# Attention with exact top-32 by chunk maxima: repair by quarters, joined normalising, moved short copies, 22 chunks a row

## What was changed

It has four parts.

- The row is cut into 22 chunks instead of 24; all candidate lists shrink in proportion.
- The reciprocal and the multiply that normalise the output run once per four heads on VectorE, not once per head; PSUM's `ps_u` holds all four heads, and TensorE's transposed output goes one step earlier.
- ScalarE's two short copies (`shift`, the row maxima for Exp, and `take_out`, the output) go to the step of four in which it has no Sign pass; `mark` on TensorE waits for `shift` only ahead of its last two matmuls.
- The counts are kept per quarter of a tile (32 rows). `repair` collects up to four flagged quarters, one for each quarter position, from different tiles and redoes them in one turn; each brings its own keys, mask and values. Loads go out from the queues of SyncE and ScalarE, the queries arrive once and are spread over the six terms by a matmul, and GpSimd places the result.

```diff
-        self.CH = 24
+        self.CH = 22
...
             def mark(H, n):
                 u, j = H // HG % 2, H % HG
-                if n == 0:
-                    pe.wait_ge(shifted, H + 1)
                 if H or n:
                     pe.wait_ge(expd, PAIRS * H + n)
...
                         nc.tensor.matmul(ps_e[:, i * S + qt * P:i * S + (qt + 1) * P], side[:, (QT * H + qt) % SIDES, keys],
                                          big[:], start=False, stop=False)
+                if n == 0:
+                    pe.wait_ge(shifted, H + 1)
+                for i in range(2):
+                    keys = slice((2 * n + i) * P, (2 * n + i + 1) * P)
                     mm = nc.tensor.matmul(ps_e[:, i * S:(i + 1) * S], ks[:, u, j, keys], qs[:, u, j, :],
                                           start=False, stop=True)
...
-                    mm = nc.tensor.matmul(ps_c[0:TILES, :], row_of[:, i, :], side[:, T % SIDES, h * 512:(h + 1) * 512],
+                    mm = nc.tensor.matmul(ps_c[0:QUADS * TILES, :], row_of[:, i * QUADS * TILES:(i + 1) * QUADS * TILES], side[:, T % SIDES, h * 512:(h + 1) * 512],
                                           start=(i == 0 and h == 0), stop=(i == TILES - 1 and h == S2 // 512 - 1))
...
             def turn_out(H):
+                I, j = divmod(H, HG)
                 pe.wait_ge(out_sb, H + 1)
-                if H:
-                    pe.wait_ge(normed, H)
+                if I and j == 0:
+                    pe.wait_ge(normed, I)
                 for qt in range(QT):
-                    mm = nc.tensor.matmul(ps_u[:, qt * VW:(qt + 1) * VW], outT[:, H % 2, qt * P:(qt + 1) * P], stack[:],
+                    mm = nc.tensor.matmul(ps_u[:, (j * QT + qt) * VW:(j * QT + qt + 1) * VW], outT[:, H % 2, qt * P:(qt + 1) * P], stack[:],
                                           start=True, stop=True)
...
-                H, n = head_at(s, 15)
+                H, n = head_at(s, 14)
                 if H is not None and n == 0:
                     turn_out(H)
...
-                H, n = head_at(s, 7)
+                H, n = head_at(s, FIRST)
                 if H is not None and n == 0:
                     shift(H)
-                H, n = head_at(s, FIRST)
                 if H is not None:
                     exp(H, n)
-                H, n = head_at(s, 14)
+                H, n = head_at(s, 13)
                 if H is not None and n == 0:
                     take_out(H)
...
-            def invert(H):
-                dve.wait_ge(out_turned, H + 1)
-                nc.vector.reciprocal(rden[:, H % 2, :], ps_u[:, 0:QT * VW].rearrange("p (t c) -> p t c", c=VW)[:, :, DK]
+            def invert(I):
+                dve.wait_ge(out_turned, HG * (I + 1))
+                nc.vector.reciprocal(rden[:, I % 2], ps_u[:].rearrange("p (j t c) -> p j t c", j=HG, c=VW)[:, :, :, DK]
                                      ).then_inc(recip, 1)
...
+            def normalise(I):
+                dve.wait_ge(recip, I + 1)
+                heads = slice(I % G * HG * DK, (I % G + 1) * HG * DK)
+                nc.vector.tensor_tensor(attn[:, I // G * QT:(I // G + 1) * QT, heads].rearrange("p t (j d) -> p t j d", j=HG),
+                                        ps_u[:].rearrange("p (j t c) -> p t j c", j=HG, c=VW)[:, :, :, 0:DK],
+                                        rden[:, I % 2].rearrange("p j t -> p t j").unsqueeze(3).broadcast_to([P, QT, HG, DK]),
+                                        ALU.mult).then_inc(normed, 1)
...
-                    if H is not None and n == 0 and p == 1:
-                        invert(H)
-                    if H is not None and n == 0 and p == 4:
-                        normalise(H)
+                    if H is not None and n == 0 and H % HG == HG - 1 and p == 1:
+                        invert(H // HG)
+                    if H is not None and n == 0 and H % HG == HG - 1 and p == 4:
+                        normalise(H // HG)
...
+        def load_quarter(eng, i, c, loaded):
+            tile = tile_at(eng, i, c)
+            I, t, j = tile // (QT * H) * G + tile // HG % G, tile // H % QT, tile % HG
+            eng.dma_start(qu[:, c, :], scr["q"].rearrange("i (r j) n -> i r j n", j=HG)[I, :, j, bass.ds(t * P + QR * c, QR)]
+                          ).then_inc(loaded, 16)
+            for term, part, n in pl.k_spans:
+                eng.dma_start(k[term * DK:(term + n) * DK, c, :],
+                              scr["k"].rearrange("i (r j) n -> i r j n", j=HG)[I, part * DK:(part + n) * DK, j, :]
+                              ).then_inc(loaded, 16)
+            eng.dma_start(mask[rows_of[c]], io["mask"].rearrange("b (t p) s -> (b t) p s", p=P)
+                          [tile // H, QR * c:QR * (c + 1), :]).then_inc(in_mask, 16)
...
+            def scores(i):
+                take(pe, in_sp, 16 * PARTS)
+                take(pe, in_act, 16 * PARTS)
+                nc.tensor.matmul(ps_q[0:KR, 0:P], spread[:], qu[:].rearrange("r c n -> r (c n)"), start=True, stop=True
+                                 ).then_inc(q_spread, 1)
+                take(pe, q_sb)
                 for h in range(S2 // 512):
-                    mm = nc.tensor.matmul(ps_s[:, h * 512:(h + 1) * 512], q[:], k[:, h * 512:(h + 1) * 512],
-                                          start=True, stop=True)
+                    for c in range(QUADS):
+                        mm = nc.tensor.matmul(ps_s[rows_of[c], h * 512:(h + 1) * 512], q[:, rows_of[c]],
+                                              k[:, c, h * 512:(h + 1) * 512], start=True, stop=True, tile_position=(0, QR * c))
                 mm.then_inc(scored, 1)
...
                 for c in range(KB):
-                    mm = nc.tensor.matmul(ps_o[0:VW, :], v[:, c, :], exT[:, c * P:(c + 1) * P],
+                    mm = nc.tensor.matmul(ps_o[:, 0:QUADS * VW], exT[:, c * P:(c + 1) * P], v[:, :, c, :],
                                           start=(c == 0), stop=(c == KB - 1))
                 mm.then_inc(out_ready, 1)
-                take(pe, out_sb)
-                nc.tensor.transpose(ps_u[:, 0:VW], outT[:], ident[0:VW, 0:VW]).then_inc(out_turned, 1)
...
+            def normalise(i):
+                take(dve, out_ready)
+                dve.sem_inc(v_free, 1)
+                link(V.reciprocal(rden[:], ps_o[:, DK:DK + 1]))
+                take(dve, placed)
+                for c, rows in enumerate(rows_of):
+                    ins = V.tensor_scalar(fixed[rows, :], ps_o[rows, VW * c:VW * c + DK], rden[rows, :], None, ALU.mult)
+                link(ins)
+                dve.sem_inc(fixed_ready, 1)
```

More of the change, by code:

```diff
@@ L41, in __init__ @@
         self.SHIFT = 3
+        self.QUADS = 4
+        self.QR = P // self.QUADS
         self.TILES = self.QT * self.HG
@@ L332, in attend_constants @@
     SHIFT = pl.SHIFT
+    QUADS = pl.QUADS
     ks, vs, ident, identb, big, onesb, floor, stack, blank, row_of = (
@@ L355, in attend_constants @@
     nc.gpsimd.tensor_copy(identb[:], ident[:]).then_inc(consts, 1)
-    for i in range(TILES):
-        nc.gpsimd.memset(row_of[:, i, i:i + 1], 1.0).then_inc(consts, 1)
+    for c in range(QUADS):
+        pool.wait_ge(consts, 10 + c)
+        ends = (c * TILES, c * TILES + (TILES - 1) * (QUADS * TILES + 1) + 1)
+        nc.gpsimd.memset(row_of[pl.QR * c:pl.QR * (c + 1), ends[0]:ends[1]:QUADS * TILES + 1], 1.0).then_inc(consts, 1)
 def attend(nc, pl, io, scr, keep):
@@ L410, in attend @@
         blank = keep["blank"]
-        rden = sb("a_rden", [P, 2, QT])
+        rden = sb("a_rden", [P, 2, HG, QT])
         row_of = keep["row_of"]
@@ L825, in repair @@
     G, TILES, KB, HG, DK, VW, KR, S2, QT = pl.G, pl.TILES, pl.KB, pl.HG, pl.DK, pl.VS, pl.KR, pl.S2, pl.QT
+    QUADS, QR = pl.QUADS, pl.QR
     NT = pl.ITER * TILES
+    KU = 3 * DK
+    PARTS = QUADS // 2 * (1 + len(pl.k_spans))
+    H = pl.H
     attn, lows, nonzero, odd = keep["attn"], keep["lows"], keep["nonzero"], keep["odd"]
@@ L831, in repair @@
         sem = lambda name: ctx.enter_context(nc.semaphore(name))
-        ones = sb("g_ones", [P, 1])
+        blocks = sb("g_blocks", [P, P])
         ident = sb("g_ident", [P, P])
[L835 to L840, removed]
-        total = sb("g_total", [1, 1], I32)
[L842 to L845, removed]
+        spread = sb("g_spread", [KU, KR], BF16)
+        countup = sb("g_countup", [P, NT])
+        flat = sb("g_flat", [P, TILES, pl.ITER])
+        bad = sb("g_bad", [P, NT])
+        mask_bad = sb("g_mask_bad", [P, pl.TT])
+        number = sb("g_number", [P, 1])
+        eight = sb("g_eight", [P, 8])
+        most = sb("g_most", [1, 8])
+        total = sb("g_total", [1, 1], I32)
+        flagged_tiles = sb("g_flagged", [P, NT + 1], I32)
+        qu = sb("g_qu", [KU, QUADS, QR], BF16)
+        q = sb("g_q", [KR, QUADS * QR], BF16)
+        k = sb("g_k", [KR, QUADS, S2], BF16)
+        v = sb("g_v", [P, QUADS, KB, VW])
         mask = sb("g_mask", [P, S2], I32)
@@ L852, in repair @@
```

(190 more changed lines are left out.)

21 lines of the change are left out of this document (7 added, 14 removed).

## The program it belongs to

```python
# B=8, S=512 queries, S2=1024 keys, D=256, H=16 heads, DK=16, topk=32
q = (layernorm(x) @ Wq.T + bq).reshape(B, S, H, DK).transpose(0, 2, 1, 3)
k = (ctx @ Wk.T + bk).reshape(B, S2, H, DK).transpose(0, 2, 1, 3)
v = (ctx @ Wv.T + bv).reshape(B, S2, H, DK).transpose(0, 2, 1, 3)
scores = einsum('bhqd,bhkd->bhqk', q, k) / sqrt(DK)
scores = where(mask[:, None] == 0, -1e9, scores)      # the mask here is all ones
vals, idx = top_k(scores, 32)
p = softmax(vals)
ctx = einsum('bhqk,bhqkd->bhqd', p, take_along_axis(v, idx))
x = x + tanh(g_xattn) * (ctx.reshape(B, S, D) @ Wo.T + bo)
x = x + tanh(g_ffn) * moe(layernorm(x))               # 8 experts, two per row, capacity 640
```

## The kernel as it stood

| what | us |
|---|---|
| time, median of 3 runs | 3032.92 (3030.52 to 3033.0) |
| time of the profiled execution | 3030.43 |
| its span | 3028.5 |
| PE (TensorE) busy, whole span | 2553.2 |
| DVE (VectorE) busy | 2583.6 |
| ACT (ScalarE) busy | 1846.4 |
| POOL (GpSimd) busy | 1740.9 |
| `attend` in its steady part | about 300 to 1985 |
| `repair`, first and last clearing of its score tile | 1985.9 and 2102.1 |
| `route`, then `experts` | to about 2290, then to the end |

### Profiler output for the unedited kernel

One profiled execution on the slowest core, in us unless ns is written; L12 is line 12 of the kernel. 1 busy time (PEld: TensorE's weight loads), 2 busy tenths in 40 slices (PEclk: granted clock), 3 DMA queues, 4 the chain that ended last, 5 costly groups with the idle time before them and its releaser, 6 DMA issues. The chain is left out here.

```text
span 3028.5 us, 68495 instructions
## 1 busy us (share of the span) xinstructions
PE 2553.2 (84%) x18828; PEld 1633.4 (54%) x18829; DVE 2583.6 (85%) x18341; ACT 1846.4 (61%) x2384; POOL 1740.9 (57%) x3807
## 2 busy tenths in 40 slices
PE   8948888888888888888888888824644999999998
PEld 5514444444444444444444444412544999999998
DVE  6869999999999999999999999768554777777774
ACT  2238898988988988989898898811221222222222
POOL 2028888888888888888888888600261111111212
PEclk9969999999999999999999999955767999999999
DMA  6851121121121211212112112011332222222221
GB/s 205 256 147 37 28 58 42 28 63 37 35 55 37 63 28 37 63 28 51 48 28 63 37 33 58 2 43 44 95 119 100 72 70 67 58 65 62 56 45 18
DMA packets 106572, 187.82 MB, mean 62 GB/s; under 512 B 26321, under 2 KB 68561, under 8 KB 103121
## 3 DMA queue, kind: packets, MB, share of 16 engines
q1 hardware_dynamic: 79952, 153.41, 18.6%
q0 software_dynamic: 17920, 29.52, 4.6%
q10 hardware_dynamic: 8320, 0.56, 0.2%
HBM read 123.87 MB, written 61.64 MB: 61 GB/s over the span
## 5 line engine op out<-in xcount | busy, mean ns | idle before, releaser
L657 DVE MAX8 a_cand<-a_sc 128x8 f32<-128x43 f32 (+1 forms) x12288 | 1568.0, 195 | 22.1 <-ACT a_sc L596 22.1
L596 ACT COPY a_sc<-a_ps_s 128x1024 f32<-128x1024 f32 x512 | 520.7, 1017 | 131.7 <-PE a_ps_s L497 129.0
L607 ACT ACTIVATE a_pT<-a_ps_e 128x1024 f32<-128x1024 f32 x512 | 521.5, 1019 | 88.4 <-PE a_ps_e L518 85.2
L514 PE MATMUL a_ps_e<-a_floor,a_onesb 128*128 128x384 bf16 x1024 | 337.2, 329 | 199.6 <-ACT a_pT L607 197.1
L1512 POOL DMA_INDIRECT out<-e_y,e_xin x80 | 124.1, 1551 | 609.0 <-ACT e_y L1637 578.9
L589 ACT ACTIVATE a_side<-a_sc,a_next_under 128x1024 bf16<-128x1024 f32 x384 | 445.6, 1160 | 2.7 <-POOL a_next_under L754 2.4
L516 PE MATMUL a_ps_e<-a_big,a_side 128*128 128x128 bf16 x4096 | 394.8, 219 | 0.0
L516 PEld LDWEIGHTS a_ps_e<-a_big,a_side 128*128 128x128 bf16 x4096 | 313.8, 97 | 145.0 <-issue 0.6
L518 PE MATMUL a_ps_e<-a_qs,a_ks 99*128 99x512 bf16 x1024 | 391.0, 382 | 0.0
L551 PE MATMUL a_ps_o<-a_pT,a_vs 128*32 128x512 f32 x2048 | 368.7, 602 | 1.1 <-ACT a_pT L607 1.1
L1569 PE MATMUL e_ps_gu<-e_xh,e_wl 128*128 128x256 f32 x1280 | 362.1, 283 | 5.2 <-DVE e_xl L1648 5.2
(11 more groups left out here) (223 smaller groups left out, 5240.3 us busy)
## 6 DMA issues: line engine op xcount, KB each, us to landing
a_mask<-in_mask SPq DMA_DIRECT2D x32, 512.0 KB, 6.0
a_ks<-scr_k SPq DMA_DIRECT2D x32, 384.0 KB, 4.5
a_qs<-scr_q SPq DMA_DIRECT2D x192, 64.0 KB, 5.2
scr_disp<-a_blank SPq DMA_DIRECT2D x16, 650.0 KB, 7.3
e_xin<-scr_disp SPq DMA_DIRECT2D x40, 260.0 KB, 2.8
a_vs<-scr_v SPq DMA_DIRECT2D x32, 272.0 KB, 5.3
p_ctxT<-in_ctxT POOLq DMA_DIRECT2D x8, 1024.0 KB, 9.4
a_ks<-scr_k SPq DMA_DIRECT2D x32, 256.0 KB, 5.4
```

The costliest lines, as they stand in the source:

```text
L514: nc.tensor.matmul(ps_e[:, i * S + OWN * P:(i + 1) * S], onesb[:], floor[:], start=True, stop=False)
L596: nc.scalar.copy(sc[:, T % SCORES, :], ps_s[:]).then_inc(copied, 1)
L607: nc.scalar.activation(pT[:, 2 * n:2 * n + 2, :].rearrange("p k q -> p (k q)"), ps_e[:], ACT.Exp).then_inc(expd, 1)
L657: ins = nc.vector.max(c[:, 8 + n:8 + n + 7 * CH + 1:CH], sc[:, T % SCORES, pl.cut[n]:pl.cut[n + 1]])
```

## Forecast, written ahead of the run

The prediction took VectorE to bound the attention pipeline. From 3033 us it took 87 us for the attention and 20 us for repair, giving 2926 us, range 2880 to 2975.

## Timing with the edit

Slower: a run takes 1.6% more time than it did.

The change makes the kernel slower: 3078.99 us (median of 4, 3076.43 to 3081.37) against 3032.24 us (median of 4, 3030.52 to 3033.0), a ratio of 1.0155 with a 95% interval of 1.0137 to 1.0172. The profiled execution took 3076.43 us, its span 3074.7 us, 46.2 us more than before.

A forecast was written before the change was run, and what follows sets the result against it.

The forecast's parts named there:

- VectorE sets the pace: Attention pipeline, 300 to 1990 us: VectorE was taken as the limit, busy for 1637.76 of 1690 us.
- 107 us off VectorE's work: Attention on VectorE: fewer, shorter chunks save 77 us, joined normalising 30 us; 87 us of it was expected to show.
- The step: Attention tile step: 3.5 us before, from about 482 steps in the stretch; VectorE would drop to 3.2 us.
- my 3.3 us: Attention tile step expected after the change, with ScalarE and TensorE busy 3.1 us and handing over single buffers.
- the way to the slower side: Attention: later Shift copy adds 0.1 us a step; repair needs more than 8 turns; 3090 us, slower given 0.04.
- Repair was forecast: Repair after attention: perhaps 15 flagged rows, about 6 turns of perhaps 17 us, 5 us more setup; about 20 us saved.

## Afterwards

### Why the prediction was wrong

**The main cause.** The attention is paced by the exchange between TensorE and ScalarE over single PSUM buffers, and the change lengthened that exchange: the attention took 77.2 us more. On the way from the kernel before to the changed one the attention took, from its first to its last score copy: 1742.2 us before; 1775.3 us with the quarter counts, 22 chunks, the joined normalising and the reordered mark matmuls (+33.1); 1749.5 us with the output copy and output transposes moved as well (-25.8); 1819.4 us with the Shift copy moved as well (+69.9). The Shift copy's move (the copy of the row maxima, from a step with a Sign pass to right ahead of its Exp) is the largest term: put back alone, it takes the changed kernel from 3078.99 to 3006.41 us, below the 3030.55 us of before beside it. The wider count (64 output columns instead of 16) is the second: alone in the kernel before it costs 38.4 us of the attention. Repair gave back 30.8 us. The sizes depend on the order: both moves together, 44.1 us on this way, cost 25.4 us when they are made alone in the kernel before (with the new order of the mark matmuls). Why they cost about 19 us more on top of the other parts stays open.

**"VectorE sets the pace" was the step that failed.** It came from its busy share, 1637.76 of 1690 us. But an engine that is busy 97% of the time need not be the one that the others wait for. The waits of the kernel before, from 500 to 1900 us, show whom TensorE and ScalarE wait for (engine, line waited for, releaser: us in total, times, longest):

```profile
PE a_ps_e L514 <- ACT a_pT L607: 160.7, 204, 0.8
...
ACT a_sc L596 <- PE a_ps_s L497: 77.7, 179, 0.9
ACT a_pT L607 <- PE a_ps_e L518: 62.2, 103, 0.6
...
DVE a_rden L695 <- PE a_ps_u L560: 0.5, 3, 0.2
```

They wait for each other; no wait of theirs in this view is for VectorE or GpSimd. With VectorE's two savings alone (22 chunks and the joined normalising in the kernel before) a head, four tile steps, stayed at 13.69 us, while VectorE's busy time fell by 68.7 us in 1600. VectorE was locked to TensorE's transposes of the output, which the kernel before shows in its timeline:

```profile
999.83 0.83 PE L560 MATMUL a_ps_u<-a_stack,a_outT 128*128 128x32 f32 x6
```

They end at 1000.67 (the line's 999.83 and 0.83 are rounded), and the Reciprocal that reads them starts at 1000.71; over 80 heads the distance is 0.036 to 0.038 us each time. So it was held by them in every head, but by so little that the wait views book 0.5 us in all from 500 to 1900 us. With the counting matmul alone widened, VectorE's work the same, the distance stayed at 0.037 to 0.038 us, and the longer exchange came out as VectorE's wait:

```profile
DVE a_rden L695 <- PE a_ps_u L560: 43.8, 100, 0.4
```

VectorE (1585.24 of 1600 us busy) and the exchange ran within a per cent of each other, so an estimate is that taking work from either alone could bring no more than that per cent; for VectorE this was run. The forecast took 107 us off VectorE's work and expected 87 of them to show; the attention got 1.0. The work itself was mis-sized as well: it fell by about 0.15 us a step (68.7 us in 468 steps), where the forecast had 0.21.

The Trainium skill says, in "Perfetto Trace Analysis", section "Identifying the Most-Contended Engine", to find the engine with the highest occupancy and to optimise this engine first. This case's traces differ: the engine with the highest busy time was VectorE, and 68.7 us less of it moved the attention by 1.0 us.

**The step was mis-sized too.** I divided 1690 us by 482 steps and got 3.5 us, of which VectorE would fill 3.4. The window ran on past the attention's end at 1973 us; from the first to the last copy a step was 1742.2 / 511 = 3.41 us, so VectorE's 3.4 left hardly any room. As it stood, the exchange did no better than this 3.41, as the run with VectorE's savings alone shows, and my 3.3 us for it, worked out from busy sums of 3.1 us, had nothing behind it. Busy sums leave out the hand-overs.

**The Shift copy's wait was named, as the way to the slower side, but priced too low and set off against a saving that did not come.** There it was to add 0.1 us a step, 0.4 us a head; the stretch that it stands in grew by 0.70. That way's 3090 us came near the measured 3078.99 by luck: its other half, repair in more than 8 turns, did not happen (5 turns), and the wider count, which it left out, stood in its place. ScalarE in the changed kernel:

```profile
1008.14 1.01 ACT L617 ACTIVATE a_pT<-a_ps_e 128x1024 f32<-128x1024 f32 x1
1009.04 1.01 ACT L606 COPY a_sc<-a_ps_s 128x1024 f32<-128x1024 f32 x1
1010.08 0.58 ACT L611 CAST a_qs<-a_ps_r 3x512 bf16<-3x512 f32 x1
1011.36 1.02 ACT L617 ACTIVATE a_pT<-a_ps_e 128x1024 f32<-128x1024 f32 x1 [0.70 <-PE a_ps_e L527]
```

and TensorE beside it:

```profile
1009.77 0.39 PE L521 MATMUL a_ps_e<-a_big,a_side 128*128 128x128 bf16 x4
1010.71 0.61 PE L527 MATMUL a_ps_e<-a_qs,a_ks 99*128 99x512 bf16 x2 [0.56 <-ACT a_qs L611]
```

Copy, Shift copy, two matmuls and Exp now stand in one chain: TensorE waits 0.56 us for ScalarE, then ScalarE 0.70 us for TensorE, and from Exp to Exp it is 3.22 us. In the kernel before, the same stretch took 2.52 us: TensorE built the next mark right behind the Exp, in the shadow of the score copy.

```profile
1003.10 1.01 ACT L607 ACTIVATE a_pT<-a_ps_e 128x1024 f32<-128x1024 f32 x1
1004.00 1.01 ACT L596 COPY a_sc<-a_ps_s 128x1024 f32<-128x1024 f32 x1
1005.62 1.02 ACT L607 ACTIVATE a_pT<-a_ps_e 128x1024 f32<-128x1024 f32 x1 [0.60 <-PE a_ps_e L518]
```

That is 0.70 us a head, 90 us in 128. What the short copies freed in the other steps came only in part: between a head's second and third Exp 1.1 us of ScalarE's copies are gone, and the stretch fell by 0.87 us on average (4.08 to 3.21); the next one, third to fourth, grew by 0.25 us (3.20 to 3.45).

**The step without a Sign pass was not free.** It had been where ScalarE passed over the mask and summed the counts, each in one head of four, within its wait for TensorE's scores. The stretch from the first to the second Exp of a head took 3.90 us before with the mask pass in it and 3.88 in all other heads; in the changed kernel the output copy stands there too and waits for the values:

```profile
1025.68 1.02 ACT L617 ACTIVATE a_pT<-a_ps_e 128x1024 f32<-128x1024 f32 x1 [0.70 <-PE a_ps_e L527]
1027.26 0.59 ACT L624 COPY a_outT<-a_ps_o 128x512 f32<-128x512 f32 x1 [0.55 <-PE a_ps_o L560]
1027.74 1.06 ACT L631 ACTIVATE a_sign<-a_mask 128x1024 bf16<-128x1024 int32 x1
...
1030.73 1.02 ACT L617 ACTIVATE a_pT<-a_ps_e 128x1024 f32<-128x1024 f32 x1
```

It is 5.05 us with the mask pass, 4.58 with the sum of the counts and 4.04 in the other two heads of four. With the output copy and the output transposes alone put back it is 4.04 in every head, so 1.01 and 0.54 us come with that move, each in one head of four; the 4.04 instead of 3.88 is the wider count's, which alone makes it 4.04 too. Its move still came out as a gain: with the Shift copy in its old place it takes the attention from 1775.3 to 1749.5 us.

**The counting matmul was left out of the prediction.** Its 64 columns seemed to cost nothing, since its own row hardly changes (383 to 393 ns). But before, it ran beside the value matmuls; TensorE in the kernel before (`a_ps_c` is the count, `a_ps_o` the values):

```profile
1005.51 0.38 PE L528 MATMUL a_ps_c<-a_side,a_row_of 128*16 128x512 bf16 x1
1005.52 0.63 PE L551 MATMUL a_ps_o<-a_pT,a_vs 128*32 128x512 f32 x3
1005.73 0.38 PE L528 MATMUL a_ps_c<-a_side,a_row_of 128*16 128x512 bf16 x1
1005.95 1.02 PE L551 MATMUL a_ps_o<-a_pT,a_vs 128*32 128x512 f32 x5
```

and with the 64 columns as the only change:

```profile
1003.61 0.62 PE L528 MATMUL a_ps_c<-a_side,a_row_of 128*64 128x512 bf16 x2
1004.16 1.07 PE L551 MATMUL a_ps_o<-a_pT,a_vs 128*32 128x512 f32 x8
```

From the first count to the end of the values it is 1.46 us before (1005.51 to 1006.97) and 1.62 us after (1003.61 to 1005.23): 0.16 us, twice a head, on the path to the next score copy. That is the 0.31 us a head that the kernel with the 64 columns alone lost, and the starts of Exp, which do not depend on where a matmul ends, show it in the same places: the two stretches with value matmuls grew by 0.15 and 0.16 us, the other two by nothing.

The Trainium skill says, in "TensorEngine Tiling (Array Packing)", section "Key Properties", that different tiles of the array can load weights and multiply in parallel, and that changing the tiling mode, not just the tile, drains TensorE. This case's traces agree as far as they go: the count of 16 columns and three of the first four value matmuls of 32 start 0.01 us apart; with 64 columns the first value matmul starts 0.55 us after the first count, when the two counts (0.62 us) are nearly over. A count of 32 columns was not run, so that the limit lies just there is not shown.

**Repair was forecast well in kind.** Fewer chunks flag more: with 22 chunks and whole tiles it took 14 turns (I had said perhaps 15), by quarters 5 (I had said 6) instead of 8, each 16.8 us (17), with 6.5 us more ahead of the first (5): 30.8 us saved where I had said 20.

### What to carry to other kernels

Ask of the busiest engine who waits for it: where TensorE and ScalarE hand single buffers to and fro and wait only for each other, their ring is the pace, and work taken from a third engine that runs a per cent ahead of it turns into waiting. Before a short instruction is moved into a "free" step, look whom it then stands ahead of: 0.58 us of copy between a buffer's producer and its consumer lengthened that stretch by 0.70 us a head here, and two steps earlier the head as a whole was 0.56 us shorter (13.75 against 14.31 us). And a matmul's columns can be paid for by its neighbour: look in the timeline whether the two started together before you widen one.

### What had not been expected of the hardware

- Counting matmuls of 16 columns and value matmuls of 32 columns started within 0.01 us of each other; with 64 columns for the count, zeros though 48 of them are, they ran one after the other, and the kernel went from 3030.43 to 3069.93 us by that alone.
- An engine can be held by another in every head and the wait views hardly show it: VectorE's Reciprocal started 0.036 to 0.038 us after TensorE's transposes in each of 80 heads of 13.69 us, with 0.5 us of wait booked in 1400 us.
